# One-hot compares that also write an accumulator column, in a recommendation tower

## The edit

The compare that makes a one-hot step gets a second operation, an addition, and writes the accumulated value of each partition into a column of a new small tensor. No other instruction reads that tensor. The one-hot values stay as they were.

```diff
         onehot = sb("onehot", [P, OH_BUFS, 2, CHUNK], F32R)
+
+        found = sb("found", [P, OH_BUFS], F32)
...
                 nc.vector.tensor_scalar(onehot[0:VP, n % OH_BUFS, 0:many, :], ids_b[0:VP, unit % IDS_BUFS, 0:many, :],
-                                        row_no[UNIT_STEPS[u]][0:VP, s:s + 1], None, ALU.is_equal).then_inc(hot_ready, 1)
+                                        row_no[UNIT_STEPS[u]][0:VP, s:s + 1], 0.0, ALU.is_equal, ALU.add,
+                                        accum_out=found[0:VP, n % OH_BUFS:n % OH_BUFS + 1]).then_inc(hot_ready, 1)
```

## The program it belongs to

```python
e = jnp.stack([tbl_0[ids[:, 0]], ..., tbl_25[ids[:, 25]]], axis=1)      # (2048, 26, 128)
combined = jnp.concatenate([dense_output[:, None, :], e], axis=1)       # (2048, 27, 128)
interactions = jnp.einsum('bfd,bgd->bfg', combined, combined)
z = jnp.concatenate([dense_output, interactions[:, iu, ju]], axis=1)    # pairs f < g
h = jnp.concatenate([z, r_dense_output], axis=1)
h = jnp.maximum(h @ W_top1 + b_top1, 0.0)                               # 607 -> 512
h = jnp.maximum(h @ W_top2 + b_top2, 0.0)                               # 512 -> 256
y = h @ W_top3                                                          # 256 -> 1
```

## Baseline

| what | value |
|---|---|
| time, median of 3 runs | 411.3 us (410.13 to 412.61) |
| the profiled execution: its own time, its span | 412.26 us, 410.4 us |
| TensorE (PE) busy | 347.7 us, 85% of the span |
| VectorE (DVE) busy | 217.0 us, 53%, 446 instructions |
| ScalarE (ACT) busy | 158.3 us, 39% |
| GpSimd (POOL) busy | 282.7 us, 69%, 284 instructions |
| one-hot compares, all (line 706) | 326, 143.6 us busy |
| chain that ended last | PE 56%, POOL 24%, issue 10%, DMA 4%, ACT 3%, DVE 2% |

### Profiler output for the unedited kernel

One profiled execution on the slowest core, in us unless ns is written; L12 is line 12 of the kernel. 1 busy time (PEld: TensorE's weight loads), 2 busy tenths in 40 slices (PEclk: granted clock), 3 DMA queues, 4 the chain that ended last, 5 costly groups with the idle time before them and its releaser, 6 DMA issues.

```text
span 410.4 us, 9788 instructions
## 1 busy us (share of the span) xinstructions
PE 347.7 (85%) x4060; PEld 323.5 (79%) x4060; DVE 217.0 (53%) x446; ACT 158.3 (39%) x282; POOL 282.7 (69%) x284
## 2 busy tenths in 40 slices
PE   0197796987899799979999699999999879957877
PEld 0197696977889699879989699799989778956765
DVE  0397686776527573567437473477447651631110
ACT  2246343433335252443425252354335322552323
POOL 5787777777777777777777777777777777770000
PEclk9998986998999899998999699999999989995889
DMA  4997495456314752476334562356244721241300
GB/s 108 261 258 154 122 209 143 89 135 143 80 47 120 134 130 65 76 139 138 86 63 113 139 126 58 74 136 155 71 77 111 165 75 53 88 103 38 66 7 0
DMA packets 52867, 44.66 MB, mean 109 GB/s; under 512 B 33420, under 2 KB 44948, under 8 KB 52824
## 3 DMA queue, kind: packets, MB, share of 16 engines
q0 software_dynamic: 8832, 18.11, 16.7%
q1 hardware_dynamic: 34408, 16.76, 16.6%
q10 hardware_dynamic: 9584, 9.18, 12.8%
HBM read 38.04 MB, written 5.98 MB: 107 GB/s over the span
## 4 chain that ended last, share of the span: by engine, by line
PE 56%; POOL 24%; issue 10%; DMA 4%; ACT 3%; DVE 2%; POOLq 0%; ACTq 0%; DVEq 0%
POOL rows L459 24%; PE ps_hot L496 22%; PE ps_gram L516 11%; PE ps_mlp L541 10%; PE ps_mlp L547 6%; PE ps_turn L482 5%; DMA rows<-in_tbl,idx 3%; PE ps_mlp L551 2%; DVE x_lo L733 1%; ACT x_hi L570 1%; DMA idx<-in_ids 1%; PE ps_turn L541 1%; ACT x L570 1%; POOLq L201 0%; ACT y L570 0%
## 5 line engine op out<-in xcount | busy, mean ns | idle before, releaser
L459 POOL DMA_INDIRECT rows<-in_tbl,idx x276 | 281.8, 1021 | 86.8 <-issue 81.4
L706 DVE TENSOR_SCALAR onehot<-ids_b,row_no 125x512 fp32r<-125x512 int32 (+1 forms) x326 | 143.6, 484 | 85.7 <-PE ps_hot L496 84.8
L496 PE MATMUL ps_hot<-onehot,tab_hi 125*128 125x256 f32 x588 | 167.9, 316 | 24.5 <-DVE onehot L706 24.5
L496 PE MATMUL ps_hot<-onehot,tab_lo 125*128 125x256 f32 x588 | 156.7, 297 | 0.0
L496 PEld LDWEIGHTS ps_hot<-onehot,tab_hi 125*128 125x128 f32 x588 | 121.5, 207 | 30.4 <-issue 14.5
L496 PEld LDWEIGHTS ps_hot<-onehot,tab_lo 125*128 125x128 f32 x588 | 121.8, 207 | 0.2
L516 PE MATMUL ps_gram<-x 128*54 128x54 f32 x2048 | 62.5, 221 | 13.8 <-issue 9.4
L516 PEld LDWEIGHTS ps_gram<-x 128*54 128x54 f32 x2048 | 58.4, 137 | 18.6 <-issue 11.3
L346 DVE COPY cells<-ps_gram 54x432 f32<-54x432 f32 x64 | 39.0, 611 | 52.4 <-PE ps_gram L516 43.2
L482 PE MATMUL ps_turn<-ident,rows 128*128 128x128 f32 x292 | 47.5, 286 | 16.3 <-DMA rows<-in_tbl,idx 13.3
L570 ACT ACTIVATE x<-ps_hot 128x256 f32<-128x256 f32 (+2 forms) x54 | 33.6, 673 | 60.8 <-PE ps_hot L496 57.5
(11 more groups left out here) (40 smaller groups left out, 126.2 us busy)
## 6 DMA issues: line engine op xcount, KB each, us to landing
ids_b<-in_ids_t ACTq DMA_DIRECT2D x31, 256.0 KB
gram_scratch<-cells SPq DMA_DIRECT2D x64, 91.1 KB
rows<-in_tbl,idx POOLq DMA_INDIRECT x276, 2.5
pairs<-gram_scratch SPq DMA_DIRECT2D x96, 26.0 KB
x<-in_tbl SPq DMA_DIRECT2D x3, 448.0 KB
ids_b<-in_ids_t ACTq DMA_DIRECT2D x8, 128.0 KB
rows<-in_r_dense_output SPq DMA_DIRECT2D x16, 64.0 KB
w<-in_tbl SPq DMA_DIRECT2D x2, 448.0 KB
```

The lines of the kernel that those rows point to most:

```text
L459: pool.indirect_dma_start(rows[:, t % 2, row_slot[f], :], None, tables[f - 1], bass.IndirectOffsetOnAxis(ap=idx[:, t, f - 1:f], axis=0)).t ...
L496: last = nc.tensor.matmul(ps_hot[unit % 2][:, j, :], tab[0:VP, s, :], onehot[0:VP, n % OH_BUFS, j, :], start=(s == 0 and part == 0 and j = ...
L706: nc.vector.tensor_scalar(onehot[0:VP, n % OH_BUFS, 0:many, :], ids_b[0:VP, unit % IDS_BUFS, 0:many, :], row_no[UNIT_STEPS[u]][0:VP, s:s + ...
```

## Timing with the edit

Slower: a run takes 0.9% more time than it did.

The changed kernel takes 414.97 us (median of 20 runs, 412.68 to 418.77), the kernel before 411.58 us (20 runs, 409.3 to 414.08). The ratio is 1.009, with a 95% interval from 1.0065 to 1.0114: slower by about 0.9%. The profiled execution after took 414.8 us and has a span of 412.6 us.

The account below looks back on a forecast made before the run. The prediction took TensorE and GpSimd together to bound the kernel in steady state, with little room on VectorE. It summed 411.3 + 15 (seven chunks) + 4 (opening) - 6 (freed gathers) = 424 us, range 406 to 441 us.

Parts of the forecast that it names:

- the direction: Whole kernel: slower, 424 us, with chances of 0.74 for slower, 0.08 for the same and 0.18 for faster.
- A wide compare would cost 0.18 to 0.35 us more: VectorE's wide compares: losing their speed advantage costs about 0.18 us, writing the column between nothing and 0.17 us.
- Each full chunk would lose about 2.2 us: Stretch 142 to 154 us: 20 slower compares add 3.6 to 7.0 us against 3.0 us free; 2.2 is the middle.
- Seven chunks would lose this, 15 us in all: Dense-layer splits of seven chunks: 2.2 us lost at each, 15 us added to the kernel's time.
- The opening would add 4 us: Opening, where compares also follow each other closely: slower compares may add 4 us.
- GpSimd gives back 6 us: 276 gathers, 22 us above their minimum in all: if part is contention with fast compares, 6 us comes back.
- the sum: Whole kernel: 411.3 + 15 + 4 - 6 = 424 us.
- the second limit: Steady state: GpSimd bounds the kernel together with TensorE, its gathers following one another almost without a gap.
- The predicted other side: Whole kernel: column nearly free, all gathers at their minimum, TensorE waits less for rows, about 398 us; faster had chance 0.18.

## Afterwards

### Why the direction was right and the size was not

The main cause: the accumulating compare is slower and makes TensorE late, but the end of the kernel before was set by its gathers, and most of the lateness fell into time in which TensorE had been waiting for gathered rows. One mark per chunk shows it, the split of `pairs` on VectorE behind which the dense layers wait. By the fifth of the seven marks the changed kernel was 10.7 us late. In the last two intervals between marks it won back 8.5 us, for there TensorE had waited 8.0 us for rows and then run at a lowered clock, and now it comes so late that the rows are always there: its last transposes of rows begin at 376.95 us, 4.3 us after those of before, which began as soon as the last rows had landed.

Four measured times show that the two limits do not add up. With accumulating compares over half as many columns in nearly every step (half of those lookups left out) the kernel took 399.6 us; with a memset in front of each gather on top, which put a gather back to its old 1.32 us from start to start, it took 410.0 us, about the time of before. The gathers can thus hold this kernel at about 411 us. With full compares the same memset made 416.7 us out of 415.0 us: slow or fast, the gathers hardly matter once the compares are slow. The longer compares cost 15.4 us where the gathers are fast, but 6.7 us where they are slow.

The prediction's points, one by one:

- *A wide compare would cost 0.18 to 0.35 us more, since it loses its speed and writes a column.* Right. The compare went from 512 to 741 ns, and a separate read of the accumulator takes 82 ns; from start to start a wide step took between 0.43 and 0.48 us and now takes 0.67 us.
- *Each full chunk would lose about 2.2 us, because a split for the dense layers waits behind the compares.* Right in place and nearly in size: the first four intervals between the marks grew by 2.7, 2.3, 2.6 and 3.4 us, 11.0 us together.
- *Seven chunks would lose this, 15 us in all.* Near as the cost of the compares with fast gathers (15.4 us), wrong as a change of the time. In the fifth and sixth interval the kernel before was waiting for gathers, and these intervals became 1.8 and 6.7 us shorter, in spite of the slower compares.
- *The opening would add 4 us.* Wrong, and put in without a working. At the first mark the changed kernel was 0.2 us early. Before the change the chain up to there ran mostly over gathers; now it runs over compares, table parts and TensorE. The freed gathers may have paid for the slower compares here, since with the memset in front of each gather the first mark came 3 us later; no run shows the two apart.
- *Against this, GpSimd gives back 6 us, as its gathers are no longer held up by the fast compares.* The gathers were set free as said: the mean one fell from 1021 to 959 ns, and the last one started at 361.2 instead of 369.3 us. But 1.8 + 6.7 = 8.5 us came back for another reason, TensorE's late arrival: with the gathers slowed again by the memset, the changed kernel's last two intervals stayed at 45.07 and 38.05 us (45.08 and 38.06 us without). By the whole time (416.7 against 415.0 us) the freed gathers were worth 1.7 us, within the noise, or about 3 us if one sets aside that the end of that run was 1.5 us shorter at a higher clock; what they were worth lies in the opening. That the forecast 6 us is near the 8.5 us is luck. Of the 8.5 us, 1.85 us is clock: before, TensorE had waited for rows and ran the next 128 products in 5.54 us at a granted clock of 0.61 (a mixture of 1.2 and 2.4 GHz); now they take 3.69 us at 1.00.

The step that failed is the sum. It put 15 + 4 - 6 = 13 us on top of the measured time, with the slower compares of the opening and of all seven chunks at their full cost, as if all of that time were made by TensorE and VectorE, though the prediction itself named GpSimd as the second limit. The measured 415.0 us lies inside the stated 406 to 441 us, but the change is 3.4 us, a quarter of the forecast one. The profile had the facts that spoke against it. The gathers ran nearly without a gap until 369.3 us, 41 us before the end, and GpSimd waited only 2.4 us for TensorE in all. The chain lay on gathers for most of the way to 104 us, on TensorE from 105 to 313 us, and on gathers again from 313 to 369 us, so only between 105 and 313 us could slower compares lengthen it by their full cost. The lateness from there, 11.0 us, had then to be set against the 8.0 us of TensorE's waits for rows from 301 us on. That leaves 3.0 us, a rough sum after the fact, which leaves out the compares of the last chunks and the clock.

The predicted other side, about 398 us with the gathers free and the column nearly free, comes close to the 399.6 us of the kernel with short compares. It did not come about because the compare is not free.

The Trainium skill, page "SBUF — State Buffer", section "Who interferes with whom", says that tensor_scalar can enter modes that lock the ports shared with GpSimd, but not in the form that writes out its accumulator. The runs agree: with the change the mean gather fell by 62 ns, and in the stretch from 299.8 to 317 us of the changed kernel each gather took 0.94 or 0.95 us.

One more thing stays open: the kernel of 399.6 us differs from the changed one not only in VectorE's time, since half of the one-hot columns keep old values; whether the data matters to TensorE was not tried. Its granted clock, 0.965, is close to the 0.975 of the changed kernel.

### What to carry to other kernels

Before adding up costs, ask which chain holds the kernel at each stage, and whether the change also alters an engine that it doesn't touch: here a second output on VectorE made GpSimd's gathers 6% shorter. Costs and gains on two parallel chains do not add; the slower chain sets the time, so a large loss on one can show as a small one if the other had been the limit. A lateness that arises early costs nothing as far as it falls into a later wait for something else: add up those waits first (here 8.0 us for rows). When a cost and a gain come out nearly level, a gain at the place expected is not yet proof of its cause: slow the freed chain again (here with a memset in front of each gather) and see whether the gain goes. Check in the trace that it really slows.

### What the runs showed of the hardware

A subtraction with two inputs in SBUF also holds a gather up, not only the fast compare. The timeline of the changed kernel:

```profile
156.49 0.95 DVE L736 TENSOR_TENSOR x_lo<-pairs,x_hi 117x768 fp32r<-117x768 f32 x1
157.02 1.24 POOL L461 DMA_INDIRECT rows<-in_tbl,idx  x1 [0.30 <-issue]
```

The gather ran 0.30 us over its usual 0.94 us; it had begun 0.42 us before the subtraction's end at 157.44 us. In the whole changed kernel ten gathers took over 0.97 us. Nine of them began while such a subtraction ran, and eight of these overran by 0.11 to 0.14 us less than what was left of the subtraction (0.92 us with 1.05 us left, 0.62 with 0.74, 0.30 with 0.42). The tenth was the first gather of all. One that had begun before a subtraction was not held: from 299.85 us on it took 0.95 us, with the subtraction starting at 299.94 us. So no gather was held beside the accumulating compares alone, while before the change 70 gathers took over 0.97 us beside plain compares with no subtraction running. The nine overran by 3.9 us together, which is most of the excess that is left in the changed kernel: (959 - 940) x 276 = 5 us, of 22 us before.

It isn't the sum of VectorE's time in plain compares that counts for the gathers. With a small accumulating instruction in front of each plain compare these compares took 151.6 us, a little more than the 144.7 us before, and yet the mean gather fell from 1021 to 982 ns.

A memset of 0.12 us between two gathers cost GpSimd nothing: it fits into the 0.30 us of issue. One of 0.18 us lengthened the step from 1.25 to about 1.3 us.
